# A fused attention and routed-attention kernel: tasks of two side layers moved to other slots, and one addition on GpSimd taken out

## The chip, the cores and the metric

The kernel runs on one core of a Trainium2 chip (the chip has eight). The metric is the device time in microseconds of one execution, as the median of several. PE is TensorE (PEld its weight loads), DVE is VectorE, ACT is ScalarE, POOL is GpSimd and SP is SyncE, which here only issues DMAs.

## The reference

An input of 8 sequences x 512 tokens x 128 channels goes through four layers, each added to its input after a layer norm:

```python
x = x + attn_a(layernorm(x), Wq, Wk, Wv, Wfc)          # layer a
x = x + ffn(layernorm(x), Wq, Wkv, Ws, Wo, bo)         # the routed layer f
x = x + attn_b(layernorm(x), W_qkv, W_out)             # layer b
x = x + ffn(layernorm(x), Wq, Wkv, Ws, Wo, bo)         # f again

# a: 16 heads of 8; within each token, heads attend to heads
scores = einsum('bshd,bstd->bsht', Q, K) / sqrt(8)
out = einsum('bsht,bstd->bshd', softmax(scores), V)
# b: causal linear attention over buckets of 64 tokens
q = softmax(q) * 8 ** -0.5 ; k = exp(k)
context = shifted_cumsum(einsum('bhnsd,bhnse->bhnde', b_k, b_v))
attn = einsum('bhnsd,bhnde,bhns->bhnse', b_q, context, 1 / max(den, 1e-6))
# f: 8 heads of 64, full attention over 512 tokens, output gated by the top 3 of 8 sigmoids
attn = softmax(einsum('bhid,bhjd->bhij', q * 64 ** -0.5, k))
proj = einsum('bhtd,hde->bhte', attn @ v, Wo) + bo
y = einsum('bhte,bth->bte', proj, scores_topk)
```

## The kernel before

All of x lies in SBUF (`x_all`). The work is cut into 16 **periods**, one for each sequence and f layer (`PERIODS`, n = 0 to 15): n = 0 to 7 is the first f layer, n = 8 to 15 the second. A period has 32 **slots** (`UNITS`), one for each of 8 heads x 4 tiles of 128 tokens. For slot u:

- PE makes the scores of slot u+2 (two matmuls, `scores_step`, L1719 and L1720: products of high and low parts), then transposes the probabilities of slot u (`turn_step`, L1727);
- DVE takes the maxima of slot u+2 (`max_step`, L1255);
- ACT copies the transposed probabilities of slot u out of PSUM (`move_step`, L987) and then makes the exponentials of slot u+2 (`exp_step`, L981).

There are three banks for scores and two for `turned`, so no engine runs far ahead. Around this core, each engine does the **tasks** of its slot, in an order written out by hand as tables of slot numbers; each engine has its own program and they meet at semaphores alone. An engine that waits for a task holds back all that stands behind it.

`Places` has the tasks of f: `misc` (projections of q, k, v of a pair of heads, the transposed input of the next period `xt+`, its gate logits), `pv` (the products with v for a pair of heads, 16 matmuls into `heads_out`, L1742), `scale` (reciprocals of the row sums, times the gate on POOL, L779), `turn` (their transposition on DVE, L1272; in the next slots SP writes them to DRAM and reads them back in rows), `out` (`heads_out` times scale, L1278), `wo` (output projection by token tile, L1755 and L1757), `wo_add` (its sum into `x_all`, L1285), `gate`, `marks` (the ranking of the gate, DVE and POOL), `norm`, `rstd`, `xn` (next layer norm), `place_gate` and `store` (SP). `FIRST_PLACES` is for n < 7, `SECOND_PLACES` for the rest. "3-" is the last pair of the period before. SP copies q and k of a pair to the places where the scores read them, by `place_q` and `place_k` (L609 to L622); the scores of slots 8, 16 and 24 are the first that need the next pair.

Beside it runs one **side job** per period, layer a or layer b of one sequence. It starts in one period (the head, slots 13 to 31) and ends in the next (the tail; numbers over 31 are slots of the next period: 34 is slot 2). Jobs of a are m = 2 to 7: their heads lie in periods 0 to 5, their tails in 1 to 6. Jobs of b have heads in periods 6 to 13 and tails in 7 to 14. The first two jobs of a are done ahead of period 0, but the rest of the second (`REST_...`) lies in period 0. The tasks of a: norm, transposes of the normalised input `s_xn` (`A_XT`), projections by tile (`A_QKV`), then the attention among heads, which isn't done on PE: POOL makes a product of 2048 elements per partition for each of four token tiles (`G_SCORES`, L566) into one of two buffers of `a_prod`, DVE sums it in two halves (`A_SCORES`, L1359), maxima (`A_MAX`), a subtraction on POOL (`G_SUBTRACT`, L823), exponentials on ACT (`A_EXP`, L1012), their sums, and the same pair of steps for the values (`G_VALUES`, L578; `A_VALUES`, L1392), a normalisation on POOL (`G_NORMALISE`, L831), and transposes of its output `s_o` (`A_OT`), a projection (`A_FC`) and an addition (`A_ADD`) through the one PSUM bank `side`. `TREE_SCORES` names tiles whose scores product POOL halves itself: it adds the upper half to the lower, and DVE then sums half as many:

```python
v = summed_view(prod_of(m, kind, t), kind)
n = v.shape[-1] // 2
nc.gpsimd.tensor_tensor(v[:, :, :, 0:n], v[:, :, :, 0:n], v[:, :, :, n:2 * n], ALU.add)\
    .then_inc(a_prod_ready, 1)
```

On ACT the side tasks of slot u stand at the beginning of slot u+1, ahead of its move and its exponentials. Every use of the bank `side`, and of `misc`, waits until the one before has been read (`side_claim`, `misc_claim`). The tasks of b are named alike: `B_XT` and `B_XT_LO` (high part on ACT, low part on DVE), `B_QKV` (three matmuls a tile, L1670 to L1672), `B_MAX`, `B_EXP`, `B_SOFTMAX`, `B_CTX` with `B_SUM` (contexts and their running sums), `G_MASKS` (masking on POOL), `B_ATT` with `B_OUT`.

## Time and profile before

| | |
|---|---|
| median of 3 runs | 1164.74 us (1164.24 to 1165.35) |
| the profiled execution | 1164.09 us, span 1162.4 us |
| granted TensorE clock, mean | 0.982 |
| busy: PE, DVE, ACT, POOL | 1085.8, 843.5, 811.5, 424.9 us |
| chain that ended last | PE 65%, DVE 14%, ACT 11%, POOL 5% |

The span is the stretch of the program's own instructions; the execution is 1.7 us longer. Busy time of PE is the union of its matmuls, whose ends are modelled. All times below are from the span's start. Periods begin on this clock at 57.91 (n = 0), 136.79, 207.07, 277.96 (n = 3), 348.98, 420.25, 491.37, 559.07, 626.22 (n = 8) and so on, each at the transposes of its slot 0.

### The profile page before, as it was taken

To read this page: it belongs to the slowest core of one execution; us is meant where nothing else is said; L and a number is where in the kernel's file an instruction comes from. 1 tells how busy PE (TensorE), PEld (TensorE's weight loads), DVE (VectorE), ACT (ScalarE), POOL (GpSimd) and SP (SyncE) were. 2 spreads that over 40 slices of the span, in tenths; PEclk is the share of its full clock that TensorE was granted. 3 is DMA by queue.
4 is the path that set the end of the run, shared out by engine and by line. 5 is a ranking of instruction groups with operands and counts; after the bars stand their busy time and mean duration, and the time that the engine had idled before them with its cause. 6 is when DMAs were issued, how large, how long until landed. Compare 5 with 4: busy or idle time off the path is not lost.

```text
span 1162.4 us, 18294 instructions
## 1 busy us (share of the span) xinstructions
PE 1085.8 (93%) x6268; PEld 762.1 (66%) x6268; DVE 843.5 (73%) x1737; ACT 811.5 (70%) x1941; POOL 424.9 (37%) x337
## 2 busy tenths in 40 slices
PE   7659898898999989899999999999999999999998
PEld 5546575665756657566776766677676767767665
DVE  6886977969788697886666766666776667666553
ACT  3356766766767667667868786786878678687774
POOL 7774838658295683940201002020100202020000
PEclk9799999999999999999999999999999999999999
DMA  4023433334333334243344333433444343344431
GB/s 127 0 64 93 102 84 91 83 84 100 91 84 96 88 92 100 69 107 84 90 104 109 93 87 96 107 93 96 110 101 102 89 111 90 89 110 108 122 97 43
DMA packets 74702, 107.15 MB, mean 92 GB/s; under 512 B 18008, under 2 KB 25200, under 8 KB 74608
## 3 DMA queue, kind: packets, MB, share of 16 engines
q1 hardware_dynamic: 74608, 105.97, 37.2%
q8 instruction: 50, 0.82, 0.3%
q14 instruction: 44, 0.36, 0.1%
HBM read 20.19 MB, written 2.36 MB: 19 GB/s over the span
## 4 chain that ended last, share of the span: by engine, by line
PE 65%; DVE 14%; ACT 11%; POOL 5%; issue 3%; SPq 1%; DMA 0%; DVEq 0%; POOLq 0%; ACTq 0%
PE heads_out L1742 15%; PE turned L1727 14%; PE scores L1719 8%; PE scores L1720 7%; ACT probs L981 5%; PE side L1757 5%; DVE s_o L1392 4%; DVE neg_max L1255 3%; ACT probs_t L987 3%; PE misc L1670 3%; POOL a_prod L578 2%; PE misc L1672 2%; PE misc L1671 2%; PE side L1787 1%; PE side L1798 1%
## 5 line engine op out<-in xcount | busy, mean ns | idle before, releaser
L1255 DVE TENSOR_REDUCE neg_max<-scores 128x1 f32<-128x512 f32 x512 | 343.9, 678 | 175.1 <-PE scores L1720 173.8
L987 ACT ACTIVATE probs_t<-turned 128x512 f32<-128x512 f32 x512 | 309.1, 604 | 181.6 <-PE turned L1727 179.7
L981 ACT ACTIVATE probs<-scores,neg_max 128x512 f32<-128x512 f32 x512 | 357.1, 697 | 85.2 <-DVE neg_max L1255 83.3
L1727 PE MATMUL turned<-ident,probs 128*128 128x128 f32 x2048 | 314.9, 277 | 30.8 <-ACT probs L981 29.5
L1727 PEld LDWEIGHTS turned<-ident,probs 128*128 128x128 f32 x2048 | 249.7, 141 | 114.8 <-ACT probs L981 60.9
L1719 PE MATMUL scores<-k_lo,q_rows 128*128 128x512 f32 x512 | 252.3, 493 | 1.6 <-DMA k_twice<-k_hi 0.9
L1742 PE MATMUL heads_out<-probs_t,v_sb 128*64 128x512 f32 x1008 | 230.2, 598 | 0.0
L1720 PE MATMUL scores<-k_twice,q_rows 128*128 128x512 f32 x512 | 205.5, 401 | 0.0
L779 POOL TENSOR_TENSOR scale<-gate,recip 128x8 f32<-128x8 f32 x63 | 13.6, 216 | 407.8 <-DVE recip L1263 407.8
L1742 PEld LDWEIGHTS heads_out<-probs_t,v_sb 128*64 128x64 f32 x1008 | 66.8, 136 | 118.3 <-issue 117.5
L1719 PEld LDWEIGHTS scores<-k_lo,q_rows 128*128 128x128 f32 x512 | 99.1, 194 | 60.1 <-issue 55.5
L578 POOL TENSOR_TENSOR a_prod<-a_p,s_qkv 128x2048 f32<-128x2048 f32 x26 | 118.8, 4568 | 17.8 <-DVE s_o L1392 10.9
L566 POOL TENSOR_TENSOR a_prod<-s_qkv 128x2048 f32<-128x2048 f32 x25 | 114.2, 4568 | 23.9 <-ACT s_qkv L1003 19.2
L981 ACT ACTIVATION_READ_ACCUMULATOR probs<-scores,neg_max 128x1 f32 x512 | 108.5, 212 | 0.0
L1720 PEld LDWEIGHTS scores<-k_twice,q_rows 128*128 128x128 f32 x512 | 100.0, 195 | 3.9
L1392 DVE TENSOR_REDUCE s_o<-a_prod 128x64 f32<-128x1024 f32 (+1 forms) x54 | 70.5, 1321 | 2.0 <-POOL a_prod L578 2.0
L1757 PE MATMUL side<-wo,out_t 128*128 128x128 f32 x480 | 64.2, 281 | 0.0
L1359 DVE TENSOR_REDUCE a_s<-a_prod 128x128 f32<-128x1024 f32 (+2 forms) x53 | 62.6, 1190 | 1.3 <-POOL a_prod L566 1.3
L1207 DVE TENSOR_TENSOR q_lo<-misc,q_hi 128x512 fp32r<-128x512 f32 x63 | 43.4, 689 | 27.3 <-ACT q_hi L949 26.8
L784 POOL TENSOR_TENSOR f_rstd<-f_var,minus_half 128x4 f32<-128x4 f32 x16 | 16.2, 1014 | 127.7 <-DVE f_var L1165 127.7
L1757 PEld LDWEIGHTS side<-wo,out_t 128*128 128x128 f32 x480 | 58.4, 192 | 0.0
L1207 DVE TENSOR_TENSOR k_lo<-misc,k_hi 128x512 fp32r<-128x512 f32 x63 | 43.1, 685 | 16.0 <-ACT k_hi L951 16.0
(225 smaller groups left out, 1465.7 us busy)
## 6 DMA issues: line engine op xcount, KB each, us to landing
q_rows<-q_hi SPq DMA_DIRECT2D x126, 256.0 KB, 3.8
k_twice<-k_hi SPq DMA_DIRECT2D x252, 128.0 KB, 2.4
q_rows<-q_lo SPq DMA_DIRECT2D x126, 128.0 KB, 3.9
scale_t<-scale_rows SPq DMA_DIRECT2D x126, 128.0 KB, 2.9
scale_rows<-scale_turned SPq DMA_DIRECT2D x126, 2.0 KB
out_dram<-x_all SPq DMA_DIRECT2D x7, 256.0 KB, 2.4
gate_t<-gate_turned SPq DMA_DIRECT2D x64, 12.0 KB
x_all<-in_L_attn_a_x_dram SPq DMA_DIRECT2D x2, 256.0 KB, 3.2
```

The source lines that it names most:

```text
L566: return engine.tensor_tensor(dst.rearrange("p (h t d) -> p h t d", h=AH, t=AH), q.to_broadcast([P, AH, AH, AD]), k.to_broadcast([P, AH, A ...
L578: return engine.tensor_tensor(dst.rearrange("p (h d t) -> p h d t", h=AH, d=AD), w.to_broadcast([P, AH, AD, AH]), v.to_broadcast([P, AH, A ...
L981: nc.scalar.activation(probs[:, u % 4, :], scores[u % 3][:, :], ACT.Exp, bias=neg_max[:, u:u + 1], accum_out=row_sum[:, u:u + 1]).then_inc ...
L987: nc.scalar.activation(probs_t[:, h % 4, :, t * P:(t + 1) * P], turned[u % 2][:, :].rearrange("p (c q) -> p c q", c=NT), ACT.Copy)\
L1207: nc.vector.tensor_tensor(lo, misc[:, :], hi[:, :].bitcast(fp32), ALU.subtract)\
L1255: nc.vector.tensor_reduce(neg_max[:, u:u + 1], scores[u % 3][:, :], AX.X, ALU.max, negate=True)\
L1392: ins = nc.vector.reduce_sum(s_o[:, t, :].rearrange("p (h d) -> p h d", h=AH)[:, heads, :], src[:, heads, :, 0:upto], AX.X)
L1719: nc.tensor.matmul(dst, q_rows[:, p % 2, a, 1, q], k_lo[:, p % 2, :], start=True, stop=False)
L1720: nc.tensor.matmul(dst, q_rows[:, p % 2, a, 0, q], k_twice[:, p % 2, a, :], start=False, stop=True).then_inc(scores_ready, 1)
L1727: last = nc.tensor.transpose(tile_of(turned[u % 2], c), probs[:, u % 4, c * P:(c + 1) * P], ident[:, :])
L1742: last = nc.tensor.matmul(heads_out[a * FD:(a + 1) * FD, :], v_sb[:, c, h * FD:(h + 1) * FD], probs_t[:, h % 4, c, :], start=(c == 0), sto ...
L1757: last = nc.tensor.matmul(tile_of(side, t), out_t[:, p, t * P:(t + 1) * P], wo[:, p, :], start=False, stop=(p == NP - 1))
```

## The change

It changes the numbers in the tables of slots, and nothing else in the program. `TREE_SCORES` becomes empty, so POOL no longer halves the first scores product of a job and DVE sums it whole.

```diff
--- before.py
+++ after.py
@@ -298,43 +298,43 @@
             store: int
 
         FIRST_PLACES = Places(
+            misc={1: "q1", 2: "k1", 5: "v0", 6: "v1", 7: "v2", 8: "v3", 9: "q2", 12: "k2", 16: "q3", 19: "k3", 20: "xt+", 23: "logits+", 24: "q0+", 26: "k0+"},
+            pv={4: "3-", 13: "0", 19: "1", 27: "2"}, scale={0: "3-", 9: "0", 17: "1", 22: "2"}, out={10: "3-", 15: "0", 23: "1", 30: "2"},
+            turn={5: "3-", 10: "0", 18: "1", 25: "2"},
+            wo={13: (0,), 14: (1, 2), 15: (3,)}, wo_add=15, gate=(3, 8, 11), marks=(3, 8),
+            place_gate=23, norm=14, rstd=16, xn=17, store=25)
+        SECOND_PLACES = Places(
             misc={0: "q1", 2: "k1", 5: "v0", 6: "v1", 7: "v2", 8: "v3", 9: "q2", 11: "k2", 15: "q3", 18: "k3", 20: "xt+", 23: "logits+", 24: "q0+", 26: "k0+"},
-            pv={4: "3-", 13: "0", 20: "1", 26: "2"}, scale={0: "3-", 9: "0", 16: "1", 23: "2"}, out={10: "3-", 17: "0", 24: "1", 31: "2"},
-            turn={4: "3-", 10: "0", 19: "1", 24: "2"},
-            wo={13: (0, 1), 15: (2, 3)}, wo_add=15, gate=(3, 8, 11), marks=(3, 8),
-            place_gate=22, norm=14, rstd=14, xn=17, store=18)
-        SECOND_PLACES = Places(
-            misc={0: "q1", 3: "k1", 5: "v0", 6: "v1", 7: "v2", 8: "v3", 9: "q2", 11: "k2", 15: "q3", 18: "k3", 20: "xt+", 23: "logits+", 24: "q0+", 26: "k0+"},
-            pv={3: "3-", 13: "0", 21: "1", 27: "2"}, scale={0: "3-", 8: "0", 17: "1", 22: "2"}, out={10: "3-", 18: "0", 23: "1", 31: "2"},
-            turn={2: "3-", 9: "0", 18: "1", 25: "2"},
-            wo={14: (0,), 15: (1, 2), 16: (3,)}, wo_add=16, gate=(2, 6, 11), marks=(3, 8),
-            place_gate=21, norm=13, rstd=12, xn=17, store=22)
-
-
-        A_NORM, A_XN, A_XT, A_QKV = 13, 13, 16, (17, 19, 21, 24)
-        A_SCORES = (21, 22, 23, 24, 25, 27, 27, 28)
-        A_VALUES = (30, 30, 33, 35, 36, 37, 37, 39)
-        A_MAX, A_EXP, A_SUMS, A_RECIP = (24, 29), (27, 29), (27, 36), 36
-        A_OT, A_FC, A_ADD = 41, 43, 43
-
-        B_NORM, B_XN, B_XT, B_XT_LO, B_QKV = 13, 13, 17, 17, (18, 20, 22, 23)
+            pv={4: "3-", 13: "0", 21: "1", 27: "2"}, scale={0: "3-", 8: "0", 15: "1", 23: "2"}, out={8: "3-", 19: "0", 23: "1", 31: "2"},
+            turn={3: "3-", 11: "0", 16: "1", 25: "2"},
+            wo={14: (0, 1, 2), 15: (3,)}, wo_add=15, gate=(4, 6, 10), marks=(4, 8),
+            place_gate=20, norm=12, rstd=9, xn=17, store=19)
+
+
+        A_NORM, A_XN, A_XT, A_QKV = 13, 13, 15, (17, 19, 21, 23)
+        A_SCORES = (19, 21, 22, 23, 26, 27, 27, 28)
+        A_VALUES = (30, 31, 33, 35, 35, 36, 38, 38)
+        A_MAX, A_EXP, A_SUMS, A_RECIP = (25, 29), (27, 29), (28, 36), 37
+        A_OT, A_FC, A_ADD = 40, 42, 43
+
+        B_NORM, B_XN, B_XT, B_XT_LO, B_QKV = 13, 13, 16, 17, (19, 21, 23, 24)
         B_MAX, B_EXP, B_SOFTMAX, B_QT = 25, 25, 25, 29
-        B_CTX, B_SUM, B_ATT, B_OUT = (31, 33, 36), (31, 34, 37), (37, 39), (37, 40)
+        B_CTX, B_SUM, B_ATT, B_OUT = (31, 33, 34), (31, 33, 36), (37, 38), (37, 38)
         B_OT, B_FC, B_ADD = 41, 43, 43
 
 
-        REST_SCORES, REST_SOFTMAX, REST_EXP = {2: 33, 3: 34}, {1: 37}, {0: 32, 1: 36}
-        REST_VALUES, REST_SUMS, REST_RECIP, REST_NORMALISE = (37, 38, 39, 40), (36, 39), 40, 40
-        REST_OT, REST_FC, REST_ADD = 42, 43, 43
+        REST_SCORES, REST_SOFTMAX, REST_EXP = {2: 32, 3: 35}, {1: 35}, {0: 32, 1: 35}
+        REST_VALUES, REST_SUMS, REST_RECIP, REST_NORMALISE = (35, 37, 39, 40), (36, 38), 39, 40
+        REST_OT, REST_FC, REST_ADD = 43, 44, 44
 
 
         FIRST_NORM = 14
-        G_SPLIT = 10
-        G_SIDE_RSTD, G_SCORES, G_VALUES = 13, (17, 20, 23, 23), (26, 29, 34, 34)
-        G_SUBTRACT, G_NORMALISE = (25, 28), 36
-        G_REST_VALUES = (34, 36, 36, 36)
-        G_MASKS = (34, 35, 35, 38, 38, 38, 38)
-        TREE_SCORES, TREE_VALUES = (0,), ()
+        G_SPLIT = 11
+        G_SIDE_RSTD, G_SCORES, G_VALUES = 11, (17, 21, 24, 24), (24, 28, 34, 34)
+        G_SUBTRACT, G_NORMALISE = (24, 28), 36
+        G_REST_VALUES = (33, 35, 36, 37)
+        G_MASKS = (34, 34, 38, 38, 38, 38, 39)
+        TREE_SCORES, TREE_VALUES = (), ()
 
         def runs(phase, task):
```

What the numbers do to the order is seen in three places. The first is POOL's program in periods 1 to 5, from the first scores product (L566) of a layer a job on; L803 is the halving, L779 the scale of a pair, L823 the subtraction, L578 the values product. Before:

```order
L566 TENSOR_TENSOR a_prod<-s_qkv 128x2048
L803 TENSOR_TENSOR a_prod<-a_prod 128x256x4
L566 TENSOR_TENSOR a_prod<-s_qkv 128x2048
L779 TENSOR_TENSOR scale<-gate,recip 128x4x2
L566 TENSOR_TENSOR a_prod<-s_qkv 128x2048 x2
```

And with the change:

```order
L566 TENSOR_TENSOR a_prod<-s_qkv 128x2048 x2
L779 TENSOR_TENSOR scale<-gate,recip 128x4x2
L566 TENSOR_TENSOR a_prod<-s_qkv 128x2048 x2
L823 TENSOR_TENSOR a_s<-a_s,a_max 128x512
L578 TENSOR_TENSOR a_prod<-a_p,s_qkv 128x2048
```

The halving is gone; the rest of the row is in the same order, with the second product right behind the first.

The second is PE's program in period 1, slots 15 to 17, from the transposes of slot 15 on (`wo` products are L1755 and L1757, the transposes of `s_xn` L1768, the first projection of a L1787). Before:

```order
L1727 MATMUL turned<-ident,probs 128x128 x4
L1755 MATMUL side<-bo_rows,gate_t 128x128
L1757 MATMUL side<-wo,out_t 128x128 x4
L1755 MATMUL side<-bo_rows,gate_t 128x128
L1757 MATMUL side<-wo,out_t 128x128 x4
L1719 MATMUL scores<-k_lo,q_rows 128x512
L1720 MATMUL scores<-k_twice,q_rows 128x512
L1727 MATMUL turned<-ident,probs 128x128 x4
L1768 MATMUL side<-ident,s_xn 128x128 x4
```

And with the change:

```order
L1727 MATMUL turned<-ident,probs 128x128 x4
L1755 MATMUL side<-bo_rows,gate_t 128x128
L1757 MATMUL side<-wo,out_t 128x128 x4
L1768 MATMUL side<-ident,s_xn 128x128 x4
L1719 MATMUL scores<-k_lo,q_rows 128x512
L1720 MATMUL scores<-k_twice,q_rows 128x512
L1670 MATMUL misc<-xt_lo,w_hi 128x512
L1671 MATMUL misc<-xt_hi,w_lo 128x512
L1672 MATMUL misc<-xt_hi,w_hi 128x512
L1727 MATMUL turned<-ident,probs 128x128 x4
```

The transposes of `s_xn` now come directly behind the last `wo` product; the projection of q3 stands behind them.

The third is PE in a period of layer b (n = 7), from the transposes of `s_xn` to the first projection. Before:

```order
L1768 MATMUL side<-ident,s_xn 128x128 x4
L1719 MATMUL scores<-k_lo,q_rows 128x512
L1720 MATMUL scores<-k_twice,q_rows 128x512
L1670 MATMUL misc<-xt_lo,w_hi 128x512
L1671 MATMUL misc<-xt_hi,w_lo 128x512
L1672 MATMUL misc<-xt_hi,w_hi 128x512
L1727 MATMUL turned<-ident,probs 128x128 x4
L1670 MATMUL side<-b_w_lo,b_xt_hi 128x384
L1671 MATMUL side<-b_w_hi,b_xt_lo 128x384
```

With the change, from the scores of slot 20 on (the scores of slot 19 and the turns of slot 17 stand between the transposes and these rows):

```order
L1719 MATMUL scores<-k_lo,q_rows 128x512
L1720 MATMUL scores<-k_twice,q_rows 128x512
L1670 MATMUL misc<-xt_lo,w_hi 128x512
L1671 MATMUL misc<-xt_hi,w_lo 128x512
L1672 MATMUL misc<-xt_hi,w_hi 128x512
L1727 MATMUL turned<-ident,probs 128x128 x4
L1719 MATMUL scores<-k_lo,q_rows 128x512
L1720 MATMUL scores<-k_twice,q_rows 128x512
L1727 MATMUL turned<-ident,probs 128x128 x4
L1670 MATMUL side<-b_w_lo,b_xt_hi 128x384
```

Between `s_xn` and the first projection (L1670 on `side`) there stood one slot's turns; now there are three.

## Rows read from the trace of the kernel before

**Rows 1.** Windows by period (n = 0, 3, 8, 15); counts of instructions in brackets.
```profile
core 0: us, PE busy (x) PEld busy (x) DVE busy (x) ACT busy (x) POOL busy (x), PEclk, DMA share, GB/s
57.91:136.79 78.88, 62.26 (x313) 42.74 (x313) 65.57 (x109) 51.47 (x123) 55.99 (x26) 0.91 0.33 78
...
277.96:348.98 71.02, 65.60 (x365) 44.74 (x366) 58.41 (x111) 49.45 (x120) 47.33 (x24) 0.98 0.37 90
...
626.22:693.41 67.19, 66.56 (x403) 47.63 (x402) 45.62 (x108) 50.76 (x121) 8.66 (x18) 1.00 0.39 96
...
1093.06:1162.40 69.34, 64.02 (x386) 42.73 (x384) 32.60 (x62) 42.76 (x105) 3.43 (x9) 1.00 0.32 81
```

**Rows 2.** Waits of PE in period 3: waiter, releaser, us, times, longest.
```profile
PE turned L1727 <- ACT probs L981: 3.8, 4, 2.6
...
PE side L1787 <- ACT s_xt L997: 0.5, 1, 0.5
```

**Rows 3.** Timeline of period 3's end, ACT and PE: start, length, instruction, [idle before, releaser].
```profile
346.96 0.63 ACT L1012 ACTIVATE a_p<-a_s 128x512 f32<-128x512 f32 x1 [1.17 <-POOL a_s L823]
...
344.12 0.67 PE L1727 MATMUL turned<-ident,probs 128*128 128x128 f32 x4 [2.59 <-ACT probs L981]
```

**Rows 4.** Timeline, POOL, slots 23 to 31 of period 3.
```profile
334.88 4.55 POOL L566 TENSOR_TENSOR a_prod<-s_qkv 128x2048 f32<-128x2048 f32 x1 [0.41 <-DVE a_s L1359]
...
341.42 4.49 POOL L578 TENSOR_TENSOR a_prod<-a_p,s_qkv 128x2048 f32<-128x2048 f32 x1 [0.97 <-ACT a_p L1012]
345.87 1.06 POOL L823 TENSOR_TENSOR a_s<-a_s,a_max 128x512 f32<-128x512 f32 x1
```

**Rows 5.** Chain of waits in order of time: start, length, piece.
```profile
334.84 3.58 PE heads_out L1742 x16
341.42 4.24 POOL a_prod L578
```

**Rows 6.** Groups of instructions by tile `a_prod`: durations ns min/median/max.
```profile
L1359 DVE TENSOR_REDUCE a_s<-a_prod x53: 674/1209/2287, 18.0 to 485.0; 128x128 f32<-128x1024 f32 x36, 128x128 f32<-128x512 f32 x12, 128x256 f32<-128x2048 f32 x5
...
L803 POOL TENSOR_TENSOR a_prod<-a_prod x6: 2362/2366/2370, 110.2 to 464.7; 128x1024 f32<-128x1024 f32 x6
```

**Rows 7.** Timeline, DVE and POOL, slots 3 to 8 of period 4.
```profile
355.06 1.44 DVE L1217 TENSOR_TENSOR g_gt<-g_sig 128x256 f32<-128x256 f32 x1
...
358.05 4.59 POOL L578 TENSOR_TENSOR a_prod<-a_p,s_qkv 128x2048 f32<-128x2048 f32 x1 [1.82 <-DVE s_o L1392]
...
366.30 1.09 POOL L831 TENSOR_TENSOR s_o<-s_o,a_rec 128x512 f32<-128x512 f32 x1 [1.45 <-DVE s_o L1392]
```

**Rows 8.** Timeline, PE, slot 18 of period 8; and the group of ACT's copies.
```profile
666.08 0.41 PE L1670 MATMUL side<-b_w_lo,b_xt_hi 128*128 128x384 f32 x1 [0.53 <-DVE b_xt_lo L1505]
...
L1003 ACT ACTIVATE s_qkv<-side 128x384 f32<-128x384 f32 x56 | 27.6, 493 | 0.0
```

**Rows 9.** Timeline, PE, slots 15 to 17 of period 3.
```profile
313.67 0.48 PE L1719 MATMUL scores<-k_lo,q_rows 128*128 128x512 f32 x1
...
314.70 0.66 PE L1768 MATMUL side<-ident,s_xn 128*128 128x128 f32 x4
...
316.76 0.56 PE L1787 MATMUL side<-a_w,s_xt 128*128 128x384 f32 x1 [0.49 <-ACT s_xt L997]
```

**Rows 10.** Timeline, SP and PE, period 3; DMA issues of the page; PE, period 15.
```profile
305.15 0.60 SPq L622 DMA_DIRECT2D k_twice<-k_hi  x1
...
309.13 0.50 PE L1719 MATMUL scores<-k_lo,q_rows 128*128 128x512 f32 x1
...
k_twice<-k_hi SPq DMA_DIRECT2D x252, 128.0 KB, 2.4
...
1119.79 0.47 PE L1719 MATMUL scores<-k_lo,q_rows 128*128 128x512 f32 x1 [0.89 <-DMA k_twice<-k_hi]
```

**Rows 11.** Timeline, POOL and PE, period 0.
```profile
62.68 4.53 POOL L578 TENSOR_TENSOR a_prod<-a_p,probs_t 128x2048 f32<-128x2048 f32 x1 [3.04 <-DVE a_s L1359]
...
87.16 1.09 PE L1768 MATMUL side<-ident,s_o 128*128 128x128 f32 x4 [3.58 <-DVE s_o L1402]
```

## The prediction

> **What bounds the kernel now.** I read the windows by period first, then PE's waits, then the order of time on POOL, ACT, DVE and SP at the places where PE waits. The program is 16 periods of 32 slots, and PE sets the pace of most of them. In period 8, one that carries layer b, PE is busy for 66.56 us of 67.19 [rows 1]: nothing on the other engines matters there beyond 0.6 us, give or take how the ends of matmuls are modelled. In period 3, one that carries layer a, it is 65.60 of 71.02, so 5.4 us are open; in period 0 it is 62.26 of 78.88, 16.6 us open, and in the last one 64.02 of 69.34 [rows 1]. The change removes no work from PE, so its effect is the change in PE's waits, and I add those up.
>
> PE's waits in period 3 are mainly four for ACT's `probs` (3.8 us, longest 2.6) and one of 0.5 for `s_xt` [rows 2]. The reader is to follow the 2.6 back. At 344.12 PE had waited 2.59 for the exponential of slot 30 [rows 3]. Behind it stands a queue: POOL ended the fourth scores product of layer a at 339.43 and began the first values product at 341.42 (after waiting 0.97 for ACT's `a_p`), and could do the second subtraction only at 345.87, when that product was over [rows 4]. ACT stood 1.17 us for it, until 346.96 [rows 3], with the move and the exponential of the next period's first slot queued behind. So POOL's row of 4.5 us products, and DVE's full queue beside it, set the end of the period. So the chain of waits has POOL's `a_prod` at 341.42 [rows 5], and again in four other such periods.
>
> **The change, part by part, against the profiled execution (1164.09 us; its span is 1162.4).** It lies 0.65 under the median of the runs shown, inside what runs differ by; I count 2.3 us, 0.2%, as no change.
>
> *No halving, and products and sums in other slots (six period ends, 0 to 5).* Gone is POOL's add of 2.37 us, six times; two DVE sums per job now read 1024 elements and not 512, which takes 1.21 and not 0.67 us, 1.07 us more per job [rows 6]. These two stand in slots 19 and 21, around the `heads_out` products that PE now does in slot 19 (3.58 us a pair [rows 5]); there DVE has time, so I cost them at nothing. If that cover were gone they would cost 1.07 each time. POOL's second scores product follows the first directly, 2.4 us earlier than before. The third and fourth depend on ACT's `s_qkv` copies, which come where they came, so less than 2.4 survives: I walk the fourth from 334.88 [rows 4] to about 333.1, and its end from 339.4 to about 337.7. After that ACT must still have finished the exponential of slot 29, which waits for DVE. DVE now has the third tile's first sum in slot 26 and not 25, but `heads_out` of pair 2 moves from slot 26 to 27 and gives DVE those 3.6 us just when its queue is full. I get `a_p` at 339.2 to 339.8, the values product at about 339.8 and not 341.42, the second subtraction at about 344.4 and not 345.87, and the next period's first exponential about 1.2 us earlier.
>
> What is late next: the values sums. The fourth values product must wait for DVE's sum in slot 3, which stands behind the gate's comparisons. The comparison took 1.44 us there; it stood at 355.06 and the fourth product started at 358.05 [rows 7]. DVE gets there hardly earlier (about 0.7), because slots 0 to 3 hold the same work. The normalisation, 366.30 to 367.39 [rows 7], comes after the product and after POOL's gate steps, so I move it by some 0.7 to 1.2 only; the transposes of `s_o` that read it move from slot 9 to slot 8, by more. PE, which now gains at slots 7 and 8, will stand about 1 us in slot 8. Net I take -1.3 us for each period end. Bounds: if nothing new is waited for, all of the 3.8 us of waits [rows 2] but about 1, so -2.8; if POOL's row doesn't move at all, the wait in slot 8 costs +1.1. I take the value nearest to the walk through rows 3 to 7. **Six ends: -7.8.**
>
> The Trainium skill (SBUF — State Buffer, section "SBUF: two separate sides") says that a DVE operation with two SBUF inputs and a GpSimd one lock a shared port pair and that the later one waits for the whole instruction. The trace bears it out for the comparison, 1.44 us beside a product [rows 7]. Without such a lock I would take the comparison at under half of that and each period end at about -2.3, some 6 us less in all.
>
> *Transposes of `s_xn` earlier.* In layer b they go from slot 17 to 16 and the first projection from 18 to 19. PE waited 0.53 us for `b_xt_lo` before it [rows 8]; now about two slots of PE work lie between, and DVE and ACT need only the work that they did before. The wait goes in eight periods (6 to 13): **-4.3**; bounds 0 (it turns up elsewhere) and -5.6 (start to start it is nearer to 0.7). The last projection goes from slot 23 to 24, so its copy on ACT (0.49 us [rows 8]) comes right ahead of the softmax of b, whose long wait on DVE delays the maxima; I take 0.2 of the 0.49, eight times: **+1.6**, bounds 0 and +3.9. Context sums and outputs of b move one slot or two; POOL has little else to do there, DVE's sums of slot 4 lie beside `heads_out`: nothing, and if the cover goes 0.5 a period.
>
> In layer a the transposes go from 16 to 15, directly behind the last `wo` product, whose bank DVE must first add to `x_all`. Before, the last `wo` product ended at 313.67 and the transposes started at 314.70, with a slot's scores and turns between them [rows 9]. The 1.03 is now an empty wait, while the 0.49 before the projection [rows 9] goes. By these rows that is +0.54; DVE's add ends its wait sooner where no scores lie between, so I take +0.4 (bounds -0.5, if the new wait doesn't arise, and +1.0, if the old one stays), six times: **+2.4**.
>
> *Second pair's k later, `wo` spread (FIRST_PLACES).* `k2` goes from slot 11 to 12, one `wo` tile leaves slot 13. SP issued the last of its four copies at 305.15, behind the q copies and the scale's, and a copy lands 2.4 us (median) after its issue: at about 307.6, and PE's scores that read it started at 309.13 [rows 10]. As SP was behind, not the data, the copies move by 0.5; PE wants them 1.0 earlier. That uses up the slack. I take 0.1 a time, six times: **+0.6**; bounds 0, and +1.4 if the whole move arrives. In the last period PE waited 0.89 for just this copy [rows 10]; there (SECOND_PLACES) the scale's turning goes to slot 11 and so its two DMA issues go behind the k copies: **-0.9** (bounds 0, -0.9).
>
> *Second job's rest (period 0).* DVE's sum for the third tile goes from slot 1 to 0; POOL stood 3.04 us for it before its first values product at 62.68 [rows 11]. Two maxima's time earlier is about 2 us; the chain product, sum, product runs to `s_o`, for which PE waited 3.58 until 87.16 [rows 11]. The new slot 3 heaps comparison, sum, softmax and a values sum on DVE, which gives some back; the transposes themselves move from slot 10 to 11, which lets PE run on. I take **-2.5**, bounds 0 and -5.
>
> Sum: -7.8 -4.3 +1.6 +2.4 +0.6 -0.9 -2.5 = -10.9, so 1164.1 - 10.9 = 1153.2 us.
>
> **Rivals.**
> *A. Only b and the two ends gain.* In the a periods the gain of POOL is eaten by the wait in slot 8 and by `s_xn`: the terms -7.8, +2.4 and +0.6 come to about -1. Then 1157. For it: DVE's queue between 339 and 358 has hardly a gap, and its work isn't less. Against: POOL's second subtraction, not DVE, held ACT at 346.96 [rows 3]. 0.17.
> *B. The rearrangement works better than walked.* All covers hold and the wait in slot 8 is short: -2.3 per end, no loss at `s_xn` or `k2`; the sum is about -20: 1144 to 1147. 0.15.
> *C. Slower: the earlier deadline for `s_o` in slot 8.* If the fourth values product still starts at about 358 because DVE's slot 3 is later, not earlier (it now holds two values sums behind the comparison), the normalisation stays at 366.3 to 367.4 [rows 7], and PE stands in slot 8 until then, 1.1 us worse per end than before; with 1.0 at `s_xn` and up to 0.9 at `k2`, six periods cost 6 x 3.0 = 18, against which -4.3, +1.6, -0.9 and -2.5 stand: about +12, 1176, and with half of the prices 1167. It decides from the point where the fourth product starts later than 357.5 on this clock. Against it: the first and second values products start 1.5 us earlier. 0.13.
> *D. Nothing moves*, as PE's waits only change places: 1164. PE's waits are few and short, but they have named causes that are touched. 0.05.
>
> **How the numbers follow.** The forecast (a gain of 8 to 16 us) has 0.50, A 0.17, B 0.15, C 0.13, D 0.05. The range from 1144 to 1165 leaves out C and the far end of B. Faster by over 0.2%: 0.82; the same: 0.05; slower: 0.13.
>
> **What would show it.** POOL without L803; in the a periods the fourth scores product starts over 1 us earlier against the period's slot 13, and ACT's wait for the second subtraction comes more than 1 us sooner; a new wait of PE's `side` transposes for `s_o` of about 1 us and one for `x_all` of about 1 us; no wait of `side` L1670 for `b_xt_lo`; b periods of about 66.8 us and a periods of about 70.2; no wait for `k_twice` in the last period. Wrong would be a periods of over 71 us, or b periods of over 67.2.

## The result, and the profile after

The changed kernel took **1144.46 us** (median of 4 runs, 1143.76 to 1145.0), the kernel before beside it 1164.58 (1164.24 to 1165.35): ratio 0.9826, 95% interval 0.9809 to 0.9843. The profiled execution took 1143.76 us, its span is 1142.0, the mean granted clock 0.990. Against the profiled execution of before that is -20.3 us, where -10.9 was forecast; 1144.46 lies just inside the range, at its low end.

The windows by period of the changed kernel (n = 0, 3, 8, 15), the view of [rows 1]:

```profile
57.88:130.76 72.88, 59.27 (x312) 39.87 (x312) 63.19 (x107) 50.47 (x122) 53.05 (x25) 0.95 0.35 85
271.59:340.83 69.24, 64.37 (x364) 43.59 (x364) 58.25 (x110) 49.54 (x120) 44.86 (x23) 1.00 0.38 93
612.88:679.00 66.12, 66.08 (x403) 47.56 (x402) 45.70 (x108) 50.61 (x121) 8.62 (x18) 1.00 0.40 98
1072.96:1142.00 69.04, 64.19 (x386) 42.63 (x384) 32.35 (x62) 42.64 (x105) 3.43 (x9) 1.00 0.33 82
```

Period 0 is 6.0 us shorter, period 3 is 1.8, period 8 is 1.1, the last one 0.3. Period 1 (130.76 to 202.32) is 1.3 us *longer*, 71.56 for 70.28. The reader is to see two things against [rows 1]. In period 8 PE has no open time left: 66.08 of 66.12. And PE's *busy* time fell too, by 1.2 us in period 3 and by 0.5 in period 8, with the same matmuls; the prediction only looked at waits.

PE's waits in period 3, to be laid beside [rows 2]:

```profile
PE turned L1727 <- ACT probs L981: 2.7, 3, 1.3
PE misc L1670 <- DVE q_lo L1207: 1.1, 2, 1.0
PE side L1768 <- DVE x_all L1285: 0.8, 1, 0.8
PE side L1768 <- POOL s_o L831: 0.2, 1, 0.2
```

The wait of 2.6 for the exponential of slot 30 is gone (longest now 1.3), so is the one of 0.5 for `s_xt`, and three new ones have come. The one for `q_lo` (1.0) the prediction didn't have: q1 now stands in slot 1, right ahead of k1. POOL at the end of the same period, beside [rows 4], and the fourth values product, the comparison and the normalisation of period 4, beside [rows 7]:

```profile
322.37 9.11 POOL L566 TENSOR_TENSOR a_prod<-s_qkv 128x2048 f32<-128x2048 f32 x2
331.39 1.10 POOL L823 TENSOR_TENSOR a_s<-a_s,a_max 128x512 f32<-128x512 f32 x1
333.40 4.54 POOL L578 TENSOR_TENSOR a_prod<-a_p,s_qkv 128x2048 f32<-128x2048 f32 x1 [0.91 <-ACT a_p L1012]
...
339.00 0.63 ACT L1012 ACTIVATE a_p<-a_s 128x512 f32<-128x512 f32 x1 [1.02 <-POOL a_s L823]
...
347.76 0.71 DVE L1217 TENSOR_TENSOR g_gt<-g_sig 128x256 f32<-128x256 f32 x1
...
350.02 4.58 POOL L578 TENSOR_TENSOR a_prod<-a_p,s_qkv 128x2048 f32<-128x2048 f32 x1 [1.82 <-DVE s_o L1392]
...
357.51 1.08 POOL L831 TENSOR_TENSOR s_o<-s_o,a_rec 128x512 f32<-128x512 f32 x1 [0.70 <-DVE s_o L1392]
```

To compare with before, take off each period's start (271.59 now, 277.96 before). The values product starts at 61.81 of the period and not 63.46, ACT's exponential for layer a at 67.41 and not 69.00: 1.65 and 1.6 earlier, as the prediction walked it. In period 4 (340.83 now, 348.98 before) the fourth product starts at 9.19 and not 9.07 (in period 3 at 9.17 and 9.18), the normalisation at 16.68 and not 17.32.

Period 8, PE from the transposes of `s_xn` to the first projection, where [rows 8] had the wait; now it comes in slot 19, 0.35 us after the turns ahead of it, and waits for nothing:

```profile
649.07 0.66 PE L1768 MATMUL side<-ident,s_xn 128*128 128x128 f32 x4
...
652.53 0.60 PE L1727 MATMUL turned<-ident,probs 128*128 128x128 f32 x4
652.88 0.42 PE L1670 MATMUL side<-b_w_lo,b_xt_hi 128*128 128x384 f32 x1
```

For every kernel below I add start-to-start times of slots (from a slot's first transposes, L1727, to the next slot's) and compare them with those of the kernel before. "a middle" is slots 13 to 24, "a end" slot 25 to slot 12 of the next period, both the mean of periods 1 to 3; the b columns are the same for periods 8 to 12. They are read from the profiled execution of each kernel, the times are medians. The last column is period 0 with slots 0 to 12 of period 1.

```
kernel                     us      a middle  a end   b middle  b end   start
changed kernel             1144.46   +0.31   -1.95    -0.73    -0.32   -3.4
b part alone               1155.46    0.00   +0.01    -0.70    -0.32   -0.5
halving back               1153.70   +1.80   -1.81    -0.73    -0.32   -0.8
no halving, alone          1167.28   +0.50   +0.04    +0.04     0.00   +0.5
q1 earlier                 1143.92   +0.37   -1.91    -0.74    -0.32   -3.9
b's s_xn and QKV back      1158.91   +0.31   -1.92    +0.39    +0.05   -4.5
b's last projection back   1149.15   +0.36   -1.92    -0.75    +0.05   -1.5
a's s_xn back              1144.28   +0.24   -1.94    -0.72    -0.32   -2.3
second job's rest back     1149.14   +0.32   -1.94    -0.70    -0.32   +2.2
FIRST_PLACES back          1153.94   +0.24   -0.11    -0.70    -0.32   -2.4
a's slots back             1154.00   +0.31    0.00    -0.70    -0.32   -1.7
SECOND_PLACES back         1161.23   +0.33   -1.94    +0.93    +0.13   -2.7
three tasks back           1145.88   +0.26   -1.73    -0.72    -0.32   -1.2
```

The column "start" moves by up to 3 us among kernels that don't differ there; the section on the hardware says why. The other columns repeat to 0.1 among kernels that don't differ in them.

### The profile page after: what moved, and what is told of

It is laid out like the page before. It is cut to its first block, busy times and chain, and to the rows that moved or that the text cites. A ratio compares the mean times of both kernels' runs of the same rounds, so it can differ in the third digit from the quotient of the medians.

```text
span 1142.0 us, 18288 instructions
## 1 busy us (share of the span) xinstructions
PE 1074.9 (94%) x6268; PEld 754.5 (66%) x6268; DVE 842.4 (74%) x1737; ACT 811.1 (71%) x1941; POOL 410.3 (36%) x331
## 4 chain that ended last, share of the span: by engine, by line
PE 68%; DVE 19%; ACT 5%; issue 3%; SPq 3%; POOL 2%; DMA 1%; DVEq 0%; POOLq 0%
PE heads_out L1742 15%; PE turned L1727 14%; PE scores L1719 8%; PE scores L1720 7%; DVE neg_max L1255 5%; PE side L1757 5%; DVE s_o L1392 5%; DVE a_s L1359 4%; PE misc L1670 3%; PE misc L1672 3%; PE misc L1671 3%; ACT probs L981 2%; PE side L1768 2%; PE side L1807 1%; PE side L1798 1%
## 5 line engine op out<-in xcount | busy, mean ns | idle before, releaser
L1727 PE MATMUL turned<-ident,probs 128*128 128x128 f32 x2048 | 311.7, 275 | 22.4 <-ACT probs L981 21.6
L1727 PEld LDWEIGHTS turned<-ident,probs 128*128 128x128 f32 x2048 | 248.6, 141 | 103.2 <-ACT probs L981 48.0
L1719 PE MATMUL scores<-k_lo,q_rows 128*128 128x512 f32 x512 | 248.7, 486 | 6.4 <-DMA k_twice<-k_hi 5.8
L779 POOL TENSOR_TENSOR scale<-gate,recip 128x8 f32<-128x8 f32 x63 | 13.5, 214 | 431.3 <-DVE recip L1263 431.3
L578 POOL TENSOR_TENSOR a_prod<-a_p,s_qkv 128x2048 f32<-128x2048 f32 x26 | 118.7, 4566 | 19.9 <-DVE s_o L1392 13.3
L566 POOL TENSOR_TENSOR a_prod<-s_qkv 128x2048 f32<-128x2048 f32 x25 | 113.5, 4562 | 12.2 <-ACT s_qkv L1003 9.9
L1359 DVE TENSOR_REDUCE a_s<-a_prod 128x128 f32<-128x1024 f32 (+1 forms) x53 | 69.0, 1312 | 14.1 <-POOL a_prod L566 14.1
L946 ACT ACTIVATE v_sb<-misc 128x512 f32<-128x512 f32 x64 | 38.2, 597 | 45.9 <-PE misc L1672 45.9
L1207 DVE TENSOR_TENSOR q_lo<-misc,q_hi 128x512 fp32r<-128x512 f32 x63 | 43.4, 689 | 33.7 <-ACT q_hi L949 33.6
L1757 PE MATMUL side<-wo,out_t 128*128 128x128 f32 x480 | 63.9, 281 | 0.0
L1670 PE MATMUL misc<-xt_lo,w_hi 128*128 128x512 f32 x126 | 52.8, 419 | 8.8 <-DVE q_lo L1207 8.8
```

The source lines that it names most:

```text
L566: return engine.tensor_tensor(dst.rearrange("p (h t d) -> p h t d", h=AH, t=AH), q.to_broadcast([P, AH, AH, AD]), k.to_broadcast([P, AH, A ...
L578: return engine.tensor_tensor(dst.rearrange("p (h d t) -> p h d t", h=AH, d=AD), w.to_broadcast([P, AH, AD, AH]), v.to_broadcast([P, AH, A ...
L1359: ins = nc.vector.reduce_sum(a_s[:, t * AH:(t + 1) * AH, :][:, heads, :], src[:, heads, :, 0:upto], AX.X)
L1719: nc.tensor.matmul(dst, q_rows[:, p % 2, a, 1, q], k_lo[:, p % 2, :], start=True, stop=False)
L1727: last = nc.tensor.transpose(tile_of(turned[u % 2], c), probs[:, u % 4, c * P:(c + 1) * P], ident[:, :])
L1757: last = nc.tensor.matmul(tile_of(side, t), out_t[:, p, t * P:(t + 1) * P], wo[:, p, :], start=False, stop=(p == NP - 1))
```

## The experiments

Each was timed beside the kernel before (1164.16 to 1164.52 in those sets); ratios are against that.

**1. Layer b's part alone, in the kernel before.**

```diff
-        B_NORM, B_XN, B_XT, B_XT_LO, B_QKV = 13, 13, 17, 17, (18, 20, 22, 23)
+        B_NORM, B_XN, B_XT, B_XT_LO, B_QKV = 13, 13, 16, 17, (19, 21, 23, 24)
...
```

(with B_CTX to B_OUT, SECOND_PLACES and G_MASKS of the change)

> Kernel before with the tables of layer b, G_MASKS and SECOND_PLACES of the change alone. Theory (the gain is PE's waits, period by period, and the parts don't depend on each other): periods 7 to 13 go from 67.17 to 66.1 us, period 6 loses its wait at slot 18 (about 1.1), 14 and 15 lose 0.4 and 0.2; about -9.2, so 1155.4. Rival (period 6 and the b periods gain only with the FIRST_PLACES and the a tables of the change): less than -6, so over 1158.5. By the terms of the prediction (-4.3 + 1.6 - 0.9): 1161.

Measured 1155.46 (1155.16 to 1156.45), ratio 0.9927 [0.9914, 0.9939]: -8.8 us, as the theory has it. The b columns are those of the changed kernel, the a columns zero. So the change is two parts that don't depend on each other, one of about 9 us for periods 6 to 15 and one of about 11 for the rest.

**2. The halving put back into the changed kernel.**

```diff
-        TREE_SCORES, TREE_VALUES = (), ()
+        TREE_SCORES, TREE_VALUES = (0,), ()
```

> The changed kernel with POOL's halving of the first scores product put back. Theory (POOL's row of products sets the end of an a period, and 2.4 us more of it go in front): each of the six ends comes 0.5 to 2 us later, 1147 to 1156. Rival (the row waits for ACT's s_qkv copies and for DVE's sums at its third and fourth product anyway): within 1 us of 1144.5.

Measured 1153.70, ratio 0.991 [0.9895, 0.9925]: 9.2 us slower than the changed kernel. That is in the theory's range, but at another place than it names. The table says where: a middle, 1.5 us a period, and a end hardly (-1.81 against -1.95). The rival falls. DVE in slots 19 and 20 of period 3:

```profile
325.55 0.69 DVE L1359 TENSOR_REDUCE a_s<-a_prod 128x128 f32<-128x512 f32 x1 [4.55 <-POOL a_prod L803]
```

The first sum now stands in slot 19, and with a halving ahead of it DVE stands 4.55 us for POOL; in the changed kernel the same sum waits 2.11:

```profile
317.10 1.22 DVE L1359 TENSOR_REDUCE a_s<-a_prod 128x128 f32<-128x1024 f32 x1 [2.11 <-POOL a_prod L566]
```

**3. The halving taken out of the kernel before, nothing else.**

```diff
-        TREE_SCORES, TREE_VALUES = (0,), ()
+        TREE_SCORES, TREE_VALUES = (), ()
```

> The kernel before with the halving taken out and nothing else. Theory (DVE sums 1.07 us more per job at slots 21 and 22, behind heads_out, where it isn't covered as in slot 19): between -3 and +3 us, 1161.5 to 1167.5; the gain needs the other slots. Rival (the halving alone carries the a part): -6 to -10 us, 1155 to 1158.5.

Measured 1167.28 (8 runs), ratio 1.0026 [1.0016, 1.0036]: 3 us *slower*, the far end of the theory's range; the rival falls. DVE in the old order, around slots 20 to 22 of period 3:

```profile
328.00 0.69 DVE L1255 TENSOR_REDUCE neg_max<-scores 128x1 f32<-128x512 f32 x1 [3.05 <-PE scores L1720]
328.61 1.21 DVE L1359 TENSOR_REDUCE a_s<-a_prod 128x128 f32<-128x1024 f32 x1
329.74 0.68 DVE L1255 TENSOR_REDUCE neg_max<-scores 128x1 f32<-128x512 f32 x1
330.34 1.21 DVE L1359 TENSOR_REDUCE a_s<-a_prod 128x128 f32<-128x1024 f32 x1
```

DVE idles 3.05 us while PE does `heads_out`, as it did before (3.04), and both longer sums come after it, in a full queue. Of the 1.07 us that they are longer, 0.5 a period arrive. In the changed kernel the first sum stands in slot 19, beside `heads_out`. The removal is worth -9.2 us with the new slots and +3.0 without them.

**4. q1 a slot earlier.** The new wait for `q_lo` in slot 1 undone.

```diff
-            misc={1: "q1", 2: "k1", 5: "v0", ...
+            misc={0: "q1", 2: "k1", 5: "v0", ...
```

> The changed kernel with q1 of FIRST_PLACES back in slot 0 (k1 stays in 2). Theory (k1's matmuls may start only when DVE has read q1's bank, and in adjoining slots PE waits about 1 us in periods 2 to 6 and 1.9 in period 1 for q_lo; one slot between them hides it): -4 to -8 us, 1136.5 to 1140.5. Rival (the wait only becomes one for ACT's exponentials, as DVE and ACT are full there): within 1.5 us of 1144.5.

Measured 1143.92, ratio 0.9827 [0.9813, 0.984]; against the changed kernel no difference, so the rival holds: in periods 2 to 5, slots 0 to 3 gain 0.9 a period and slots 4 to 7 lose 0.93. The trace shows where it goes. DVE's comparison and POOL's third values product in period 3, in this kernel (the period starts at 271.08):

```profile
277.21 1.56 DVE L1217 TENSOR_TENSOR g_gt<-g_sig 128x256 f32<-128x256 f32 x1
273.88 4.61 POOL L578 TENSOR_TENSOR a_prod<-a_p,s_qkv 128x2048 f32<-128x2048 f32 x1
```

and in the changed kernel (271.59):

```profile
278.50 0.73 DVE L1217 TENSOR_TENSOR g_gt<-g_sig 128x256 f32<-128x256 f32 x1
274.32 4.62 POOL L578 TENSOR_TENSOR a_prod<-a_p,s_qkv 128x2048 f32<-128x2048 f32 x1
```

DVE comes to the comparison 0.8 us earlier in the period, the comparison takes 0.8 longer, and it ends 0.3 us after POOL's product in both. POOL's product, not PE's wait, sets when DVE goes on.

**5. Layer b's transposes and projections back.**

```diff
-        B_NORM, B_XN, B_XT, B_XT_LO, B_QKV = 13, 13, 16, 17, (19, 21, 23, 24)
+        B_NORM, B_XN, B_XT, B_XT_LO, B_QKV = 13, 13, 17, 17, (18, 20, 22, 23)
```

> The changed kernel with B_XT and B_QKV as before (17; 18, 20, 22, 23). Theory (the wait for b_xt_lo costs 0.8 us start to start per head of b, and the projections' slots cost the 0.35 in slots 24 to 30): all of the 1.1 us per b period comes back, eight times: +8 to +9.5, 1152.5 to 1154. Rival (only the wait comes back; slots 24 to 30 gained by something else): +5.5 to +7, 1150 to 1151.5. By the prediction's term for the wait: +4.3.

Measured 1158.91 (1155.07 to 1159.61), ratio 0.9946 [0.9933, 0.996]: slower than the theory and the rival have it. Not 1.1 but 1.5 us come back in each b period, 1.1 of them in slots 13 to 24. PE in slot 18 of period 8, beside [rows 8]:

```profile
655.45 0.41 PE L1670 MATMUL side<-b_w_lo,b_xt_hi 128*128 128x384 f32 x1 [0.99 <-DVE b_xt_lo L1505]
```

The wait is 0.99, longer than the 0.53 of before: the b periods are then 0.4 us *longer* than in the kernel before, though their f tasks are the new ones. The profiled execution (1155.07) is the fastest of the five; the median lies 3.8 us above it, in executions with a mean granted clock of 0.982 for 0.988.

**6. Only the last projection of b back, from slot 24 to 23.**

```diff
-        B_NORM, B_XN, B_XT, B_XT_LO, B_QKV = 13, 13, 16, 17, (19, 21, 23, 24)
+        B_NORM, B_XN, B_XT, B_XT_LO, B_QKV = 13, 13, 16, 17, (19, 21, 22, 23)
```

> The changed kernel with b's third and fourth projection in slots 22 and 23, as before (first two at 19 and 21). Theory (PE's work of the last projection in slot 24 gives ACT and DVE 0.5 us more ahead of their full stretch, so moving it back costs 0.3 to 0.4 a period): +2 to +3.5, 1146.5 to 1148. Rival (by the prediction: ACT's copy right ahead of the softmax delays it by 0.2, so moving it back gains): -1 to -2, 1142.5 to 1143.5.

Measured 1149.15 (1146.33 to 1150.04), ratio 0.9862 [0.9849, 0.9876], 1.2 over the theory. All of "b end" goes: 0.36 us a period, in slots 25, 28 and 29. So the later slot is a gain of about 0.4, and the prediction had it as a loss of 0.2; the rival falls. That is 3 of the 4.7; the rest is in the column "start", which the edit doesn't touch.

**7. Layer a's transposes of `s_xn` back.**

```diff
-        A_NORM, A_XN, A_XT, A_QKV = 13, 13, 15, (17, 19, 21, 23)
+        A_NORM, A_XN, A_XT, A_QKV = 13, 13, 16, (17, 19, 21, 23)
```

> The changed kernel with A_XT back in slot 16 (projection stays in 17). Theory (the wait for x_all in slot 15, 0.8 by PE's waits and 1.03 start to start, goes and one of about 0.65 for s_xt comes): -1 to -3 us, 1141.5 to 1143.5. Rival (the two cancel): within 0.7 us of 1144.5.

Measured 1144.28, ratio 0.9825 [0.9812, 0.9839]: the same, as the rival has it. The wait for `x_all` goes (slots 13 to 16: -0.98) and one for `s_xt` comes, told as 0.65 (slots 17 to 19: +0.91).

**8. The second job's rest back.**

```diff
-        REST_SCORES, REST_SOFTMAX, REST_EXP = {2: 32, 3: 35}, {1: 35}, {0: 32, 1: 35}
+        REST_SCORES, REST_SOFTMAX, REST_EXP = {2: 33, 3: 34}, {1: 37}, {0: 32, 1: 36}
...
```

(with REST_VALUES to REST_ADD and G_REST_VALUES of before)

> The changed kernel with the second job's rest (REST_ and G_REST_VALUES) as before. Theory (the earlier first sum starts POOL's four values products 2.4 us earlier and lets s_o come sooner; period 0's slots 0 to 12 gained 3.1): +2 to +4, 1146.5 to 1148.5. Rival (period 0 gains by FIRST_PLACES, k2 behind the transposes of s_o): within 1 us of 1144.5.

Measured 1149.14, ratio 0.987 [0.9857, 0.9884]: +4.7, 0.6 over the theory; the rival falls. In period 0 the wait of [rows 11] is back; the changed kernel has none there.

```profile
PE side L1768 <- DVE s_o L1402: 3.6, 1, 3.6
```

Part of the 4.7 is the clock of period 0. Against run 6, which has about as much of the lower clock (1.2 GHz) in slots 0 to 12 of period 0 (18.1 us and here 17.1), the column "start" is 3.7 higher.

**9. The f tasks of periods 0 to 6 back.**

```diff
-            pv={4: "3-", 13: "0", 19: "1", 27: "2"}, scale={0: "3-", 9: "0", 17: "1", 22: "2"}, ...
+            pv={4: "3-", 13: "0", 20: "1", 26: "2"}, scale={0: "3-", 9: "0", 16: "1", 23: "2"}, ...
...
```

(all of FIRST_PLACES)

> The changed kernel with the f tasks of periods 0 to 6 (FIRST_PLACES) where they stood before; halving stays out, layer a's tasks stay in the new slots. Theory F (the sum without halving pays because PE's heads_out product of pair 1 moved to slot 19 and that of pair 2 to slot 27): slots 20 to 24 lose about 1 us in each of periods 0 to 5, slots 25 to 31 as much again, so +6 to +12 on 1144.3: 1150 to 1156. Rival A (layer a's own slots carry it and the f tasks matter little): within 3 us, 1141 to 1147.

Measured 1153.94, ratio 0.9911 [0.9897, 0.9924]: theory F, but at one of its two places only. "a end" falls from -1.95 to -0.11, "a middle" doesn't change. DVE at the period's end:

```profile
337.28 0.69 DVE L1255 TENSOR_REDUCE neg_max<-scores 128x1 f32<-128x512 f32 x1 [1.43 <-PE scores L1720]
```

With `heads_out` in slot 26 DVE has too little to do beside it and stands 1.43 us for the scores behind it, in front of its fullest stretch. (The run undoes the whole table; that this one number of it carries the loss is read from the wait and wasn't tried alone.) In the changed kernel (slot 27; `heads_out` from 329.75 to 333.4) it goes from `k_lo` to the sum, the maxima and two more sums without a gap:

```profile
329.58 0.69 DVE L1207 TENSOR_TENSOR k_lo<-misc,k_hi 128x512 fp32r<-128x512 f32 x1
330.19 1.21 DVE L1359 TENSOR_REDUCE a_s<-a_prod 128x128 f32<-128x1024 f32 x1
331.31 0.68 DVE L1255 TENSOR_REDUCE neg_max<-scores 128x1 f32<-128x512 f32 x1
```

**10. Layer a's own slots back**, without halving.

```diff
-        A_SCORES = (19, 21, 22, 23, 26, 27, 27, 28)
+        A_SCORES = (21, 22, 23, 24, 25, 27, 27, 28)
-        A_MAX, A_EXP, A_SUMS, A_RECIP = (25, 29), (27, 29), (28, 36), 37
+        A_MAX, A_EXP, A_SUMS, A_RECIP = (24, 29), (27, 29), (27, 36), 36
...
```

(with A_VALUES, A_OT to A_ADD, G_SCORES, G_VALUES and G_SUBTRACT)

> The changed kernel with layer a's sums, maxima, values products, subtractions and transposes of s_o (A_SCORES, A_VALUES, A_MAX, A_OT, G_SCORES, G_VALUES, G_SUBTRACT) in their old slots; halving stays out, s_xn's transposes, its projections and the f tasks stay new. Theory F (the f tasks carry it): within 3 us of 1144.3. Rival A (these slots carry it): a periods are 1 to 2 us longer each, +6 to +12, 1150 to 1156. As DVE then does the first sum in slot 21 and not 19, I expect the loss, if any, in slots 20 to 24.

Measured 1154.00, ratio 0.9912 [0.9899, 0.9926]: in the range of rival A. With run 9, which was in that of theory F, the two were not alternatives; either undoing takes all of the period end's gain. I expected this loss in slots 20 to 24, and it stands in slots 25 to 28 (+1.8). ACT and PE at the end of slot 26 of period 3:

```profile
336.30 0.69 ACT L981 ACTIVATE probs<-scores,neg_max 128x512 f32<-128x512 f32 x1 [1.97 <-DVE neg_max L1255]
...
337.13 0.66 PE L1727 MATMUL turned<-ident,probs 128*128 128x128 f32 x4 [1.58 <-ACT probs L981]
```

DVE has `q_lo`, a sum, layer a's maxima and a transposition in one row before the maxima that ACT wants; PE stands 1.58 us before it can begin the `heads_out` that would give DVE room.

**11. The f tasks of periods 7 to 15 back.**

```diff
-            wo={14: (0, 1, 2), 15: (3,)}, wo_add=15, gate=(4, 6, 10), marks=(4, 8),
+            wo={14: (0,), 15: (1, 2), 16: (3,)}, wo_add=16, gate=(2, 6, 11), marks=(3, 8),
...
```

(all of SECOND_PLACES)

> The changed kernel with the f tasks of periods 7 to 15 (SECOND_PLACES) where they stood before. Theory X (the b periods gained by the transposes of s_xn and the projections alone, which undone cost 1.5 us a period): not over 2 us slower, 1144 to 1146.5, and periods 7 to 13 within 0.2 us each. Rival Y (the f tasks share in it): periods 7 to 13 are 0.3 to 0.7 longer each, and with periods 14 and 15, which have no b head, +0.6: 1147 to 1150.

Measured 1161.23 (1158.67 to 1164.13, 11 runs), ratio 0.9979 [0.997, 0.9988]: 16.8 us slower than the changed kernel, far outside of theory X and rival Y. PE's waits in period 8:

```profile
PE side L1768 <- DVE x_all L1285: 0.8, 1, 0.8
PE turned L1727 <- ACT probs L981: 0.4, 1, 0.4
PE side L1807 <- DVE a_prod L1445: 0.2, 1, 0.2
```

`wo` ends in slot 16 in the old table, where the new `B_XT` puts the transposes of `s_xn`: both want the bank `side`, and PE waits 0.8 us until DVE has added the last `wo` tile. That is 0.9 of the 2.1 us that a b period loses; some 0.75 more are lost in slots 19 to 21 and 0.45 in slots 1 to 4 of the next period, and their causes stay open. The new transposes and projections need the new f tasks, `wo` among them: together they give -1.05 a period, the f tasks alone +0.4 and the transposes alone +1.1.

**12. Three tasks of the a periods back at once** (q1 in slot 0, k2 in slot 11, `A_XT` 16).

```diff
-            misc={1: "q1", 2: "k1", 5: "v0", 6: "v1", 7: "v2", 8: "v3", 9: "q2", 12: "k2", ...
+            misc={0: "q1", 2: "k1", 5: "v0", 6: "v1", 7: "v2", 8: "v3", 9: "q2", 11: "k2", ...
-        A_NORM, A_XN, A_XT, A_QKV = 13, 13, 15, (17, 19, 21, 23)
+        A_NORM, A_XN, A_XT, A_QKV = 13, 13, 16, (17, 19, 21, 23)
```

> The changed kernel with three tasks of periods 0 to 6 where they stood before: q1 in slot 0, k2 in slot 11, the transposes of s_xn of layer a in slot 16. Theory (each wait only moves to a later place; the first and third gave -0.5 and -0.2 alone): 1143 to 1145. Rival (the three waits for q_lo, x_all and k_twice, 2.5 us a period, go together where they did not go singly): under 1141.

Measured 1145.88 (1145.51 to 1146.3), ratio 0.9841 [0.9828, 0.9855]: 0.9 over the theory's 1145, and no sign of the rival. No kernel that I ran is faster than the changed one by more than 0.2%.

## Why the prediction was off by half

The direction and most of the places were right. The size was not, -20.3 against -10.9, and neither was the cause named first for the period ends. Term by term, from the start-to-start times:

| term | forecast | measured |
|---|---|---|
| six ends of a periods | -7.8 | -9.4 (five of -1.95, the first +0.3) |
| b's wait, and its last projection | -4.3 +1.6 | -9.2 |
| a's `s_xn`, k2 (slots 13 to 24) | +2.4 +0.6 | +2.1 |
| last period | -0.9 | -0.3, and -0.4 in period 14 |
| period 0, slots 0 to 12 | -2.5 | -3.1 |

**The step that failed most is the b periods** (6.5 of the 9.4 us). It has two errors. The wait for `b_xt_lo` was priced at the idle time that the profile tells, 0.53; from the turns of slot 18 to the projection it took 1.13 us (664.95 to 666.08), where the same step takes 0.35 now (652.53 to 652.88), so 0.78 was to be had in each period. The prediction had this reading as a bound (0.7) and didn't take it. And the last projection in slot 24 was priced at +0.2, by a worry about ACT's order, where run 6 shows -0.36. That gain came in three steps of about 0.1 us, in slots 25, 28 and 29, that no view tells as waits; probably the modelled ends of the matmuls cover them. "Nothing on the other engines matters there beyond 0.6 us" [rows 1] was the same error: period 8 gave 1.1.

**The ends of the a periods** came near in size and in their place, but not for the reason that the prediction gave first, so the size was in part luck. The times of the walk along POOL were good to 0.2 us. The wait of about 1 us in slot 8, for which it took -1.3 and not more, came to 0.2: the normalisation starts 0.64 us earlier in the period (0.7 to 1.2 were forecast), and PE itself comes to slot 8 only 0.6 earlier. The cause named first, POOL's halving gone, isn't what moved the end: with the halving back the end still gains 1.81 (run 2). It is the f tasks of FIRST_PLACES (run 9) together with layer a's own new slots (run 10); without either, next to nothing is left. By the waits that come back it is `heads_out` in slot 27 that gives DVE room, and DVE's sums and layer a's maxima that use it; single numbers of the two tables were not tried. Taking out the halving pays in the middle of the period: it keeps the sum of slot 19 from waiting longer, which would lose 1.5 us.

The first of the six ends gave nothing (+0.3): slots 25 to 31 of period 0 are 2.25 us shorter, and slots 0 to 12 of period 1 are 2.58 longer; slot 1 alone is 2.8 longer:

```profile
135.89 0.80 PE L1670 MATMUL misc<-xt_lo,w_hi 128*128 128x512 f32 x1 [1.88 <-DVE q_lo L1207]
```

That is q1's move from slot 0 to 1, a step that the prediction put at nothing without a word. The clock fell right behind it (0.66 from 135 to 140). In the other a periods the wait is 1.0 and costs nothing (run 4); here the two made a period of 71.56 us, above the 71 that the prediction named as a sign of being wrong.

The sentence that "DVE has time" for the longer sums was right for the one of slot 19 (it still waits 2.11 for POOL), and run 3 shows how much hangs on it. The prediction asked what it would cost if the cover were gone (1.07 each) but not that taking out the halving alone would make the kernel slower.

**a's `s_xn`**: the wait for `x_all` came (0.79 us against about 1), but a wait for `s_xt` is worth more than the idle time told: 0.91 start to start for 0.65 told in run 7, and in the kernel before 0.66 for 0.49 (1.09 us from the turns at 315.67 to the projection, 0.43 now). With the new slots around it the move costs nothing (run 7), not +0.4. It is the same error of reading as at `b_xt_lo`. And 313.67 in [rows 9] is the start of the scores behind the last `wo` product, not that product's end; the 1.03 worked out from it came true all the same (-0.98 in run 7). The slots 13 to 24 of periods 4 and 5 lose 0.8 to 1.0 all the same, with a wait of some 0.6 for `k_twice`, the term for k2 at one place where I spread it over six. In the last period the wait for `k_twice` shrank from 0.9 to 0.4 and didn't go, so -0.3 came and not -0.9.

**Period 0** gained 3.1 in slots 0 to 12 for a forecast of 2.5, and that is partly luck: its clock was higher than in most kernels with the same program there. Runs 11 and 7, with 10.4 and 11.1 us of the lower clock in these slots, are the nearest to the kernel before, with 10.2; they gained 2.3.

**Rivals.** The result lies where B put it. Of B's reasons, the short wait in slot 8 and the free move of `s_xn` were there, ends of -2.3 were not, and B had nothing of the b periods, which carry nearly half. C's point of decision was a fourth values product that starts later than 357.5. Against the period's start it came no earlier (9.19 for 9.07 in period 4, 9.17 for 9.18 in period 3), and yet nothing was lost, since the chain from it to the normalisation was 0.76 us shorter in period 4. C's test was put at the wrong place. C itself, A and D fell.

The comparison of [rows 7], 1.44 us beside a product, took 0.71 here; it started at 347.76 and ended 0.28 after the product that POOL had begun at 343.65 and that took 4.54. In the kernel before it ended 0.27 after its product (351.61 and 4.62), and from period 7 on, where no product stands beside it, it takes 0.42. The Trainium skill's rule that the prediction used (SBUF — State Buffer, section "SBUF: two separate sides") agrees with this. The wait was shorter because the product was nearly over, not gone; run 4 shows what it takes back when DVE comes earlier.

## What to carry to other kernels

Price a wait on a full engine by start-to-start times, not by the idle time told: on PE, over 98% busy in period 8, what was gained beyond the told idle time was as large as that time (1.1 for 0.53). A long operation of PE gave DVE room only for work that stood in DVE's queue before the next thing that depended on PE; move the work there first, then make it longer or take its helper away. Parts of a schedule don't add: undone singly, the halving, FIRST_PLACES and a's slots cost 9.2, 9.5 and 9.5 us of a common 11, so neither one part tried alone (+3.0) nor one part taken out says what the whole is worth.

## What the runs showed of the hardware

**The clock fell at the period ends and it cost nothing.** Windows of the kernel before at the end of period 3, at the end of period 1, and of kernel 1 (b part alone) at the end of period 1:

```profile
344.00:348.00 4.00, 3.68 (x13) 2.72 (x14) 3.89 (x6) 2.37 (x7) 4.00 (x3) 0.58 0.00 0
```

```profile
203.00:206.50 3.50, 2.79 (x14) 1.69 (x12) 3.50 (x5) 2.05 (x5) 3.50 (x3) 1.00 0.02 5
```

```profile
203.00:206.50 3.50, 2.90 (x10) 2.29 (x10) 3.50 (x5) 2.31 (x5) 3.50 (x3) 0.56 0.02 5
```

At five of the six ends of the kernel before, PE ran for 3.4 us at 1.2 GHz after a wait of some 2.6 us; in the changed kernel, where that wait is at most 1.3, the clock stays at 2.4 GHz in periods 2 to 6. The wait alone doesn't decide it: the end of period 1 in the kernel before has the same wait, and its clock stays up.

```profile
202.38 0.66 PE L1727 MATMUL turned<-ident,probs 128*128 128x128 f32 x4 [2.59 <-ACT probs L981]
```

With the clock up PE's busy time is less (65.60 us in period 3 of the kernel before, 64.37 in the changed one, and 64.47 in kernel 10, whose period is as long as before and has no such stretch). That is no gain: the end of period 1, which had no such stretch before, gained the same 1.95 as the others, and kernel 1, which has one there, is 0.03 longer there than the kernel before. DVE and POOL set the end, and PE's slower matmuls fit into its wait.

**In period 0 it does cost.** The same stretch of the changed kernel and of kernel 10, whose programs are the same up to there:

```profile
57.88:80.00 22.12, 14.94 (x71) 11.27 (x72) 20.75 (x23) 14.29 (x34) 20.41 (x8) 0.85 0.26 60
```

```profile
57.88:80.00 22.12, 15.92 (x59) 11.91 (x60) 19.70 (x24) 13.24 (x32) 19.23 (x8) 0.65 0.26 60
```

At 0.65 PE came to 59 matmuls where it did 71 at 0.85, and slots 0 to 12 of period 0 were 2.1 us longer. In all, these slots had 6.8 us at 1.2 GHz in the changed kernel and 19.1 in kernel 10; the seven kernels that have the same program there took from 32.8 us (6.8 at the lower clock, twice) over 33.6 (10.4 and 11.1) to between 34.6 and 35.8 (18.1 to 19.1). The column "start" differs mostly for this reason between kernels, and an edit there is known to some 3 us only. What makes the clock fall longer in one program than in another, where the code up to there is the same, stays open.
